# Edge-end rows of x1 by a store and an indirect DMA instead of one-hot products, in a two-layer graph kernel

## The chip, the cores and the metric

The kernel runs on one core of one Trainium2 chip. The metric is the device time of one execution, in microseconds (us), taken as the median of several runs. The core has TensorE (PE), VectorE (DVE), ScalarE (ACT), GpSimd (POOL) and SyncE (SP), which here only issues DMAs; they are ordered among each other by semaphores alone.

## The reference, cut to what matters

```python
# x: (16, 512, 128), adj: (512, 512); 256 edges with ends src, dst
def layer0(x):                        # 8 Euler steps on a dense graph
    h = einsum('bnd,ed->bne', x, fc_in_w) + fc_in_b
    w_eff = w * clip(d, 0, 1) @ w.T
    for _ in range(8):
        ax = einsum('nm,bmd->bnd', adj, h)
        h = h + (sigmoid(alpha)[:, None]*0.5*(ax - h) + h @ w_eff - h + x) / 8
    return h
def layer1(H):                        # attention over edges, 4 heads of 32
    Xq, Xv = H @ W_lin.T, H @ W_val.T # by head
    e = einsum('behd,hd->beh', leaky_relu(Xq[:, src] + Xq[:, dst], 0.2), a)
    e = e + log(adj[src, dst] + 1e-8)
    attn = softmax of e over the edges with the same src
    Y = segment_sum(attn * Xv[:, dst], src)
    return Y @ W_out.T
x1  = layernorm(x + layer0(x))
out = layernorm(x1 + layer1(x1))
```

## The kernel before, in words

The batch of 16 is worked in CHUNKS = 4 chunks of CB = 4 elements. A chunk's rows (512 nodes) are NT = 4 tiles of 128 partitions, its columns 4 x 128 = 512 = W. The 8 Euler steps are one polynomial of degree 8 in the graph matrix, worked baby step, giant step: `baby` (L650) multiplies x by the first and second power of the matrix (results in the PSUM banks `left`), `rights` (L662) by the nine weight matrices (bank `yps`), and `giant` (L673) by the third power, once for the s tiles (`s_tile`) and once for the out tiles (`out_tile`). Every f32 operand is split into a high and a low fp32r part: ScalarE copies the high part out of PSUM (`baby_hi`, `xt_copy`, `y_copy`, `gather_hi`), VectorE subtracts it for the low one (`baby_lo`, `xt_lo`, `y_split`, `gather_lo`), and TensorE does three products for one. `turn_x` (L644) transposes x of one batch element with four f32 transposes.

Every engine runs its own program: a `body(0)` with all the setup, a loop over chunks 1 to 3 (`chunks`, L248), and a tail. The loop body of chunk c computes layer 0 of chunk c and, between its pieces, layer norm 1, layer 1 and layer norm 2 of chunk c - 1. The order on each engine is written out by hand: that of TensorE is L731 to L882, of VectorE L1179 to L1323, of ScalarE L483 to L569, of GpSimd L346 to L377, of SP L296 to L301. Nothing reorders the instructions of an engine.

Layer norm k (1 or 2): VectorE adds (`out_add` L1118 for x1, `z_add` L1124 for r2), takes the `stats` (L1129) and `moments` (L1134); GpSimd makes the reciprocal root (`rsqrt`, L333); ScalarE applies it (`normalise`, L433), and VectorE tile 3 of norm 1 (L1143). x1 of chunk c - 1 is done in the first quarter of the iteration.

Layer 1 wants x1 at both ends of each edge, features on partitions. `x1_copy` (L442) and `x1_split` (L1151) split x1 into x1h and x1l (tiles `sh` and `sl`); `gather` (L684) multiplies them for one batch element by the one-hot matrix `pick` (columns 0 to 255: src row plus dst row; 256 to 511: dst row), eight products of 512 columns into bank att[b % 2]. Then come `lin` (L688), which gives q (into tt) and v (into vv), `leaky`, `scores` (four f32 products), the softmax on 16 rows (`softmax_max` L1160, `exponential`, `softmax_sum` L1168), `attention` (L700), `attend_values`, `av_copy` with its low part on GpSimd (L374, tile avl), `u_tile` (L709) and `z_sums` (L718). tt and vv are the lower and the upper half of tile `tv`, as is r2, from which the output is stored; `tv_free` tells that the store has landed. GpSimd also splits the next x for the baby products (`split_x`, L323), all of it in order with the rest. The two banks `att` serve turn_x, gather, lin, scores, attention, u_tile and z_sums in turn.

The tail (chunk 3's layer 1) has its own gather (L888 to L898) with the same one-hot matrix.

Of the kernel before, what the change touches and what calls it, by code (L numbers as in the profile page):

```python
# [35 lines left out]
P = 128  # L36
# [9 lines left out]
def graph_kernel(nc, x, adj, alpha, w, d, fc_w, fc_b, W_lin, W_val, a, W_out, src, dst, out):  # L46
# [22 lines left out]
    with ctx:  # L69
# [48 lines left out]

        x1h, x1l = sh, sl
# [29 lines left out]
        a_edge = small[:, 44:46]  # L149
        log_c = small[:, 46:48]  # L150
# [78 lines left out]
        stored = sem("stored")  # L229
        tv_free = sem("tv_free")  # L230
# [28 lines left out]
        def _(sp):  # L259
# [45 lines left out]
        def _(pool):  # L305
# [39 lines left out]

            def body(c, attend):  # L346
# [32 lines left out]
            def x1_split(cc, t):  # L379

                pool.wait_ge(x1_hi, NT * cc + t + 1)
# [15 lines left out]
        def _(act):  # L397
# [85 lines left out]
            def body(c, attend):  # L483
# [24 lines left out]
                else:  # L508

                    act.wait_ge(left_ready, LEFT_JOBS * c)  # L510
                    normalise(0, c - 1, 0, x1)
                    x1_copy(c - 1, 0)
# [6 lines left out]
                    x1_copy(c - 1, 2)  # L519
                    x1_copy(c - 1, 3)  # L520
                baby_hi(c, 1, 1)
                baby_hi(c, 1, 2)
                if head:

                    act.wait_ge(w_turned, 2)
                    act.activation(wh[:, :, :].rearrange("p i e -> p (i e)"), att[0][:, 0:3 * D], ACT.Copy).then_inc(w_hi, 1)
                if attend:
                    gather_hi(c - 1, 0, att[0][:, :], gh[:, 0, :])
                    gather_hi(c - 1, 1, att[1][:, :], gh[:, 1, :])
                y_copy(c, 0, 0)  # L530
                y_copy(c, 0, 1)
                if attend:
                    lin(c - 1, 0, *att)
                baby_hi(c, 2, 1)
                xt_copy(c, 2)
                if attend:

                    gather_hi(c - 1, 2, att[0][:, :], gh[:, 0, :])
                    gather_hi(c - 1, 3, att[1][:, :], gh[:, 1, :])
                baby_hi(c, 2, 2)  # L540
                if attend:
                    lin(c - 1, 1, *att)
                y_copy(c, 1, 0)
                if attend:
                    exponential(c - 1)
                y_copy(c, 1, 1)
                xt_copy(c, 3)
                baby_hi(c, 3, 1)
# [5 lines left out]
                if attend:  # L554
                    for p in range(2):
                        av_copy(c - 1, p)
                y_copy(c, 2, 0)
                y_copy(c, 2, 1)
                if attend:
                    for t in range(ET):  # L560
                        u_hi(c - 1, t)
                y_copy(c, 3, 0)
                y_copy(c, 3, 1)
# [30 lines left out]
        def _(pe):  # L594
# [136 lines left out]
            def body(c, attend):  # L731
# [41 lines left out]
                if head:  # L773
# [30 lines left out]
                if head:  # L804
                    pe.wait_ge(rows_copied, 1)
# [581 lines left out]
```

## Time and profile before

| | us |
|---|---|
| median of 3 runs | 448.29 (448.13 to 450.29) |
| span of the profiled execution | 446.7 |
| TensorE busy, 2041 products | 415.1 |
| VectorE busy | 255.4 |
| ScalarE busy | 157.1 |
| GpSimd busy | 88.0 |

Busy time tells how long an engine had an instruction running; it doesn't tell whether it set the time of a stage. For that the chain of waits is read: it goes back from the last instruction, at each step to what released it. In a timeline, the bracket behind a row gives the idle time ahead of it and who ended it. A line number can be a helper's: nearly all accumulated products carry L600, so they are told apart by their tiles.

### The profile page before, as it was taken

What the parts mean: (1) busy time and instruction counts of PE and PEld (TensorE: products, weight loads), DVE (VectorE), ACT (ScalarE), POOL (GpSimd) and SP (SyncE); (2) the same over time, 40 slices, a digit from 0 to 9 for tenths busy, and PEclk for the clock granted to TensorE, in tenths of its full rate; (3) what the DMA queues carried; (4) which work ended last, traced back from release to release, by engine and by line L of the source; (5) the groups of instructions that cost most, each with busy time, mean ns of one, the idle gap of its engine ahead of it and who ended that gap; (6) DMA issues with size and microseconds to landing.
All of it is one profiled execution on the core that took longest, in us unless ns stands there. A gap on an engine that the chain in (4) does not pass through costs nothing.

```text
span 446.7 us, 5943 instructions
## 1 busy us (share of the span) xinstructions
PE 415.1 (93%) x2041; PEld 354.6 (79%) x2041; DVE 255.4 (57%) x718; ACT 157.1 (35%) x328; POOL 88.0 (20%) x133
## 2 busy tenths in 40 slices
PE   1899999999999999999999999999999999997490
PEld 1777899897888888988888789888798898875380
DVE  5958656424766337367763382577623845785635
ACT  4322311311244323213853323147633231465012
POOL 2401030100062000103730002038400020280005
PEclk9999999999999999999999999999999999999857
DMA  7100000300000003001100030002000000020003
GB/s 213 28 2 0 1 0 1 95 1 1 0 1 1 1 0 96 0 1 47 47 0 0 0 94 0 0 23 70 0 0 0 0 0 0 10 85 0 1 0 94
DMA packets 20064, 10.24 MB, mean 23 GB/s; under 512 B 2256, under 2 KB 19536, under 8 KB 20048
## 3 DMA queue, kind: packets, MB, share of 16 engines
q1 hardware_dynamic: 18880, 9.90, 7.6%
q10 hardware_dynamic: 1104, 0.13, 0.2%
q8 instruction: 9, 0.15, 0.1%
q14 instruction: 7, 0.06, 0.0%
q0 software_dynamic: 64, 0.00, 0.0%
HBM read 5.84 MB, written 4.19 MB: 22 GB/s over the span
## 4 chain that ended last, share of the span: by engine, by line
PE 87%; DVE 5%; POOL 3%; ACT 2%; DMA 1%; issue 1%; ACTq 0%; DVEq 0%; POOLq 0%
PE yps L600 29%; PE left L659 19%; PE left L681 17%; PE att L600 16%; POOL rstd L342 2%; PE att L647 2%; DMA small<-in_L_gnn_fc_in_b_dram 1%; ACT tv L438 1%; PE yps L613 1%; DVE y2l L1201 1%; DVE p1l L980 1%; PE att L785 0%; DVE st L1131 0%; DVE smg L1174 0%; PE att L636 0%
## 5 line engine op out<-in xcount | busy, mean ns | idle before, releaser
L600 PE MATMUL yps<-rh,kth 128*128 128x384 f32 x192 | 65.5, 341 | 0.0
L600 PE MATMUL yps<-rh,ktl 128*128 128x384 f32 x192 | 64.3, 335 | 0.0
L600 PE MATMUL yps<-rl,kth 128*128 128x384 f32 x192 | 64.2, 335 | 0.0
L1084 DVE TENSOR_TENSOR y2l<-yps,y2h 128x256 fp32r<-128x256 f32 x32 | 13.5, 422 | 71.5 <-ACT y L454 71.4
L1076 DVE TENSOR_TENSOR ktl<-left,kth 128x512 fp32r<-128x512 f32 x32 | 22.0, 687 | 32.8 <-ACT kth L431 32.3
L453 ACT ACTIVATE y2h<-yps 128x256 fp32r<-128x256 f32 x32 | 12.3, 385 | 77.0 <-PE yps L600 77.0
L600 PEld LDWEIGHTS yps<-rh,kth 128*128 128x128 f32 x192 | 36.1, 188 | 2.2 <-DVE y L1086 1.3
L600 PEld LDWEIGHTS yps<-rl,kth 128*128 128x128 f32 x192 | 36.1, 188 | 0.3
L600 PEld LDWEIGHTS yps<-rh,ktl 128*128 128x128 f32 x192 | 36.0, 188 | 0.0
L339 POOL TENSOR_TENSOR moment<-moment,eps 128x8 f32<-128x8 f32 (+1 forms) x20 | 6.0, 302 | 151.2 <-DVE moment L1140 151.2
L431 ACT ACTIVATE kth<-left 128x512 fp32r<-128x512 f32 x32 | 19.1, 597 | 47.2 <-PE left L659 47.2
L342 POOL TENSOR_TENSOR rstd<-moment,nhalf 128x8 f32<-128x8 f32 (+1 forms) x20 | 29.3, 1464 | 2.5 <-POOL moment L340 0.5
L374 POOL TENSOR_TENSOR avl<-tv,avh 128x512 fp32r<-128x512 f32 x6 | 7.6, 1290 | 112.1 <-ACT avh L477 112.1
L566 ACT ACTIVATE sh<-y 128x512 fp32r<-128x512 f32 x16 | 10.1, 632 | 47.1 <-DVE y L1093 47.1
L659 PE MATMUL left<-p1h,xh 128*128 128x512 f32 x64 | 25.8, 402 | 0.4 <-DVE p1l L980 0.4
L659 PE MATMUL left<-p2h,xh 128*128 128x512 f32 x64 | 25.4, 397 | 0.0
L681 PE MATMUL left<-sh,p3h 128*128 128x512 f32 x64 | 25.3, 395 | 0.0
L681 PE MATMUL left<-y2h,p3h 128*128 128x512 f32 x64 | 25.0, 391 | 0.0
L659 PE MATMUL left<-p1h,xl 128*128 128x512 f32 x64 | 25.0, 391 | 0.0
L659 PE MATMUL left<-p1l,xh 128*128 128x512 f32 x64 | 25.0, 390 | 0.0
L681 PE MATMUL left<-sh,p3l 128*128 128x512 f32 x64 | 25.0, 390 | 0.0
L659 PE MATMUL left<-p2h,xl 128*128 128x512 f32 x64 | 24.9, 390 | 0.0
(285 smaller groups left out, 992.5 us busy)
## 6 DMA issues: line engine op xcount, KB each, us to landing
xraw<-in_x_dram SPq DMA_DIRECT2D x16, 256.0 KB, 3.9
out_dram<-tv SPq DMA_DIRECT2D x16, 256.0 KB, 2.3
x<-in_adj_dram SPq DMA_DIRECT2D x4, 256.0 KB, 4.6
tv<-in_L_gnn_src_dram SPq DMA_DIRECT2D x1, 128.0 KB, 6.3
tv<-in_L_gnn_dst_dram SPq DMA_DIRECT2D x1, 128.0 KB, 4.2
y<-in_L_gnn_w_dram ACTq DMA_DIRECT2D x1, 64.0 KB, 4.3
y<-in_L_gnn_fc_in_w_dram ACTq DMA_DIRECT2D x1, 64.0 KB, 5.1
y<-in_L_gnn_W_lin_dram SPq DMA_DIRECT2D x1, 64.0 KB, 3.7
```

What stands on the lines that cost most here:

```text
L339: pool.tensor_tensor(var, var, eps[:, 0:n, :], ALU.add).then_inc(ln_fixed[k], n)
L342: pool.tensor_tensor(rstd[:, k, ts, :], var, nhalf[:, 0:n, :], ALU.pow).then_inc(ln_rstd[k], n)
L374: pool.tensor_tensor(avl[:, 2 * p:2 * p + 2, :], vv[:, 2 * p:2 * p + 2, :], avh[:, 2 * p:2 * p + 2, :].bitcast(F32), ALU.subtract).then_in ...
L431: act.activation(kth[:, b % 2, j, :], left[(j - 1) % 2][:, :], ACT.Copy).then_inc(left_hi, 1)
L453: act.activation(y2h[:, 2 * p:2 * p + 2, b * D:(b + 1) * D], ps[:, :, 2 * D:3 * D], ACT.Copy)
L566: act.activation(sh[:, t, :], y1[:, t, :], ACT.Copy).then_inc(s_hi, 1)
L600: mm = pe.matmul(out_ap, l, r, start=(i == 0), stop=(i == len(todo) - 1))
L647: mm = pe.transpose(xt_bank(b)[:, t * P:(t + 1) * P], xraw[:, t, b * D:(b + 1) * D], ident[:, :])
L659: mm = pe.matmul(ps[:, :], l, r, start=(m == 0 and i == 0), stop=(m == NT - 1 and i == 2))
L681: mm = pe.matmul(ps[:, :], l, r, start=(m == 0 and i == 0), stop=(m == NT - 1 and i == 2))
L1076: dve.tensor_tensor(ktl[:, b % 2, j, :], left[(j - 1) % 2][:, :], kth[:, b % 2, j, :].bitcast(F32), ALU.subtract).then_inc(left_free, 1)
L1084: dve.tensor_tensor(y2l[:, rows, cols], ps[:, :, 2 * D:3 * D], y2h[:, rows, cols].bitcast(F32), ALU.subtract)
```

## The change

In the loop, the 32 one-hot products of an iteration go, with the copies and splits of x1 that fed them. Instead SP stores the four tiles of normalised x1 to a DRAM tensor x1_rows of 512 rows of 2 KB (`store_x1`); GpSimd waits for all four stores and for tv_free, then issues four indirect DMAs (`gather_ends`): for each of two tiles of 128 edges the src rows, to the odd quarters of tv, and the dst rows, to tiles 0 and 1 of sl. It adds the dst rows to the src rows (`add_ends`). Both stand in GpSimd's order ahead of `split_x(c, 3)`. TensorE turns the rows with 16 f32 transposes of 128x128 (`turn_ends`), so that att[b % 2] has what `gather` left there. The row numbers ends_u are made once in body(0) by one small VectorE copy. The tail keeps its one-hot gather; only three of its semaphore counts change.

The steps of attention are put later on TensorE, ScalarE and VectorE. On TensorE: the first two turned batch elements after baby(2, 2), lin 0 between rights(1, 0) and rights(1, 1), the third with turn_x 2 after rights(1, 1), the fourth after baby(3, 1), lin 1 after baby(3, 2), scores and turn_x 3 between the two rights 2, attention after both rights 3, u_tile between s_tile 1 and 2, z_sums 0 and 1 between s_tile 2 and 3, z_sums 2 and 3 after s_tile 3. ScalarE and VectorE follow that order. The hunks below are cut; the ones left out move the matching ScalarE and VectorE steps.

```diff
+        x1_rows = nc.dram_tensor("x1_rows", [N, W], F32, kind="Internal").ap()
+        def both_rows(t):
+            return tv[:, (2 * t + 1) * W:(2 * t + 2) * W]
+        def dst_rows(t):
+            return sl[:, t, :].bitcast(F32)
...
+        ends_u = small[:, 48:52].bitcast(U32).rearrange("p (t s) -> p t s", t=ET)
...
+            def store_x1(cc):
+                for t in range(NT):
+                    if t == NT - 1:
+                        sp.wait_ge(ln_dve[0], cc + 1)
+                    else:
+                        sp.wait_ge(ln_done[0], (NT - 1) * cc + t + 1)
+                    sp.dma_start(x1_rows[t * P:(t + 1) * P, :], x1[:, t, :]).then_inc(x1_stored, 16)
             reload_x(1)
             with sp.Fori(1, CHUNKS - 1) as c:
+                store_x1(c - 1)
                 reload_x(c + 1)
                 store(c - 1)
+            store_x1(CHUNKS - 2)
             store(CHUNKS - 2)
             store(CHUNKS - 1, True)
...
+            def gather_ends(cc):
+                pool.wait_ge(x1_stored, 16 * NT * (cc + 1))
+                pool.wait_ge(tv_free, cc + 1)
+                for t in range(ET):
+                    for s, rows in enumerate((both_rows(t), dst_rows(t))):
+                        pool.indirect_dma_start(rows, None, x1_rows, bass.IndirectOffsetOnAxis(
+                            ap=ends_u[:, t, s:s + 1], axis=0)).then_inc(ends_landed[t], 16)
+            def add_ends(cc):
+                for t in range(ET):
+                    pool.wait_ge(ends_landed[t], 32 * (cc + 1))
+                    pool.tensor_tensor(both_rows(t), both_rows(t), dst_rows(t), ALU.add).then_inc(ends_added, 1)
...
+                if attend:
+                    gather_ends(c - 1)
+                    add_ends(c - 1)
                 split_x(c, 3)
...
-                    act.wait_ge(left_ready, LEFT_JOBS * c)
                     normalise(0, c - 1, 0, x1)
-                    x1_copy(c - 1, 0)
                     baby_hi(c, 0, 1)
                     normalise(0, c - 1, 1, x1)
                     baby_hi(c, 0, 2)
-                    x1_copy(c - 1, 1)
                     xt_copy(c, 1)
                     normalise(0, c - 1, 2, x1)
...
+                baby_hi(c, 2, 1)
+                if head:
+                    xt_copy(c, 2)
+                baby_hi(c, 2, 2)
                 if attend:
                     gather_hi(c - 1, 0, att[0][:, :], gh[:, 0, :])
                     gather_hi(c - 1, 1, att[1][:, :], gh[:, 1, :])
...
                 if attend:
+                    lin(c - 1, 1, *att)
+                y_copy(c, 2, 0)
+                if attend:
+                    xt_copy(c, 3)
+                    exponential(c - 1)
+                y_copy(c, 2, 1)
+                y_copy(c, 3, 0)
+                y_copy(c, 3, 1)
+                if attend:
                     for p in range(2):
...
                 for t in range(NT):
                     act.wait_ge(left_free, LEFT_JOBS * c + S_JOB + t + 1)
                     act.activation(sh[:, t, :], y1[:, t, :], ACT.Copy).then_inc(s_hi, 1)
+                    if attend and t == 1:
+                        for i in range(ET):
+                            u_hi(c - 1, i)
                 if attend:
                     for t in range(NT):
                         normalise(1, c - 1, t, r2)
...
-            def gather(cc, b):
+            def turn_ends(cc, b):
                 cols = slice(b * D, (b + 1) * D)
-                accumulate(att[b % 2][:, :], [(x[:, t, cols], pick[:, t, :]) for t in range(NT) for x in (x1h, x1l)]).then_inc(g_ready, 1)
+                for s, rows in enumerate((both_rows, dst_rows)):
+                    for t in range(ET):
+                        mm = pe.transpose(att[b % 2][:, s * E + t * P:s * E + (t + 1) * P], rows(t)[:, cols], ident[:, :])
+                mm.then_inc(g_ready, 1)
...
-                if attend:
-                    pe.wait_ge(xt_free, CB * c + 2)
-                    pe.wait_ge(x1_lo, NT * c)
-                    gather(c - 1, 0)
-                    gather(c - 1, 1)
                 rights(c, 0, 0)
...
-                if attend:
-                    lin(c - 1, 0, gh, gl, att)
                 baby(c, 2, 1, p1h, p1l)
                 if head:
                     pe.wait_ge(rows_copied, 1)
-                else:
-                    pe.wait_ge(v_copied, 2 * c - 1)
-                    pe.wait_ge(q_leaky, 2 * c - 1)
-                turn_x(c, 2)
-                if attend:
-                    gather(c - 1, 2)
-                    pe.wait_ge(xt_free, CB * c + 3)
-                    gather(c - 1, 3)
+                    turn_x(c, 2)
                 baby(c, 2, 2, p2h, p2l)
                 if attend:
-                    lin(c - 1, 1, gh, gl, att)
+                    pe.wait_ge(xt_free, CB * c + 2)
+                    pe.wait_ge(ends_added, ET * c)
+                    turn_ends(c - 1, 0)
+                    turn_ends(c - 1, 1)
...
                 if attend:
-                    scores(c - 1, att[0][0:BH, 0:E])
+                    lin(c - 1, 0, gh, gl, att)
...
+                else:
+                    pe.wait_ge(v_copied, 2 * c - 1)
+                    pe.wait_ge(q_leaky, 2 * c - 1)
+                    turn_x(c, 2)
+                    turn_ends(c - 1, 2)
                 baby(c, 3, 1, p1h, p1l)
+                if attend:
+                    pe.wait_ge(xt_free, CB * c + 3)
+                    turn_ends(c - 1, 3)
                 baby(c, 3, 2, p2h, p2l)
-                pe.wait_ge(xt_free, CB * (c + 1))
...
                 else:
-                    attention(c - 1, *att)
+                    lin(c - 1, 1, gh, gl, att)
                 rights(c, 2, 0)
+                if attend:
+                    scores(c - 1, att[0][0:BH, 0:E])
+                    pe.wait_ge(v_copied, 2 * c)
+                    turn_x(c, 3)
...
                     turn(1, BABY)
-                else:
-                    u_tile(c - 1, 0)
-                    u_tile(c - 1, 1)
                 rights(c, 3, 0)
                 rights(c, 3, 1)
...
                 else:
-                    z_sums(c - 1, 0, att[0][:, :])
-                    z_sums(c - 1, 1, att[1][:, :])
+                    pe.wait_ge(xt_free, CB * (c + 1))
+                    attention(c - 1, *att)
...
+                else:
+                    u_tile(c - 1, 0)
+                    u_tile(c - 1, 1)
                 s_tile(c, 2)
+                if attend:
+                    z_sums(c - 1, 0, att[0][:, :])
+                    z_sums(c - 1, 1, att[1][:, :])
+                s_tile(c, 3)
                 if attend:
                     pe.wait_ge(z_sum, NT * c + 1)
                     z_sums(c - 1, 2, att[0][:, :])
-                s_tile(c, 3)
-                if attend:
                     pe.wait_ge(z_sum, NT * c + 2)
                     z_sums(c - 1, 3, att[1][:, :])
...
                 else:
                     xt_lo(c, 0)
-                    x1_split(c - 1, 0, x1h, x1l, x1_lo)
                     baby_lo(c, 0, 1)
                     baby_lo(c, 0, 2)
                     normalise(0, c - 1, 3, x1)
-                    x1_split(c - 1, 1, x1h, x1l, x1_lo)
                     xt_lo(c, 1)
-                    x1_split(c - 1, 2, x1h, x1l, x1_lo)
-                    x1_split(c - 1, 3, x1h, x1l, x1_lo)
...
                 else:
-                    leaky(c - 1, 1, att[0])
+                    gather_lo(c - 1, 0, att[0][:, :], gh[:, 0, :], gl[:, 0, :])
+                    gather_lo(c - 1, 1, att[1][:, :], gh[:, 1, :], gl[:, 1, :])
                 y_split(c, 1, 0, attend)
                 if attend:
-                    softmax_max(c - 1, att[0][0:BH, 0:E])
-                    softmax_sum(c - 1)
+                    leaky(c - 1, 0, att[0])
                 y_split(c, 1, 1, attend)
...
                 y_split(c, 2, 0, attend)
+                if attend:
+                    xt_lo(c, 3)
+                    softmax_max(c - 1, att[0][0:BH, 0:E])
                 y_split(c, 2, 1, attend)
...
-                if attend:
+                else:
+                    softmax_sum(c - 1)
...
                     z_add(c - 1, 0, att[0][:, :])
                     z_add(c - 1, 1, att[1][:, :])
                     stats(1, c - 1, 0, r2[:, 0, :])
-                s_add(c, 0)
-                    stats(1, c - 1, 1, r2[:, 1, :])
-                s_split(c, 0)
-                s_add(c, 1)
...
                     z_add(c - 1, 3, att[1][:, :])
+                    stats(1, c - 1, 1, r2[:, 1, :])
+                    moments(1, c - 1, 0, 2)
+                    stats(1, c - 1, 2, r2[:, 2, :])
                     stats(1, c - 1, 3, r2[:, 3, :])
                     moments(1, c - 1, 2, 2)
                 if head:
```

## Rows read from the trace of the kernel before

**Rows 1.** The page: busy time, share of the span, instructions of each engine.
```profile
PE 415.1 (93%) x2041; PEld 354.6 (79%) x2041; DVE 255.4 (57%) x718; ACT 157.1 (35%) x328; POOL 88.0 (20%) x133
```
**Rows 2.** Busy time by stretch: an iteration; 11.5 us in it. Last: clock, DMA, GB/s.
```profile
206.24:296.86 90.62, 90.49 (x453) 78.00 (x453) 50.92 (x136) 36.76 (x79) 20.09 (x26) 1.00 0.08 23
229.09:240.60 11.51, 11.51 (x59) 10.57 (x60) 3.89 (x8) 3.56 (x8) 1.91 (x2) 1.00 0.00 0
```
**Rows 3.** Chain of waits in the second iteration: start, length, engine, tile, line.
```profile
218.03 10.93 PE left L659 x48
229.09 3.91 PE att L600 x16
...
243.39 0.44 PE att L647 x4
243.83 3.70 PE att L600 x16
...
254.75 1.83 PE att L600 x8
```
**Rows 4.** Timeline of ScalarE in the tail: start, length, line, tiles.
```profile
393.70 3.19 ACT L438 ACTIVATE tv<-tv,shift,rstd 128x128 f32<-128x128 f32 x8 [2.69 <-POOL shift L344]
...
396.79 0.62 ACT L448 ACTIVATE y2h<-x 128x512 fp32r<-128x512 f32 x1
```
**Rows 5.** Groups of TensorE, shapes apart: the gather products in the loop.
```profile
L600 PE MATMUL att<-pick,sh 128*128 128x512 f32 x48 | 19.3, 402 | 0.4
```
**Rows 6.** Timelines of TensorE and VectorE where iteration 1 ends.
```profile
205.17 0.39 PE L600 MATMUL att<-gh,onesrc 128*128 128x512 f32 x1
...
205.37 0.69 DVE L1093 TENSOR_TENSOR y<-left,y 128x512 f32<-128x512 f32 x1 [0.50 <-PE left L681]
206.76 0.69 DVE L1097 TENSOR_TENSOR sl<-y,sh 128x512 fp32r<-128x512 f32 x1 [0.70 <-ACT sh L566]
...
208.09 0.87 DVE L1131 BATCH_NORM_STATS2 st<-tv 128x6 f32<-128x128 f32 x4
209.11 0.65 DVE L1140 BATCH_NORM_AGGREGATE moment<-st 128x2 f32<-128x6 f32 x8 [0.15 <-DVE st L1131]
209.89 0.69 DVE L1121 TENSOR_TENSOR x<-left,y 128x512 f32<-128x512 f32 x1
```
**Rows 7.** GpSimd and ScalarE there; last, GpSimd's avl group (busy, mean ns).
```profile
200.42 0.75 POOL L339 TENSOR_TENSOR moment<-moment,eps 128x8 f32<-128x8 f32 x1 [20.00 <-DVE moment L1140]
...
203.34 0.20 POOL L344 TENSOR_TENSOR shift<-moment,rstd 128x8 f32<-128x8 f32 x1
209.90 0.20 POOL L339 TENSOR_TENSOR moment<-moment,eps 128x8 f32<-128x8 f32 x1 [6.37 <-DVE moment L1140]
...
212.50 3.19 ACT L438 ACTIVATE tv<-tv,shift,rstd 128x128 f32<-128x128 f32 x8 [2.69 <-POOL shift L344]
215.71 1.28 ACT L427 ACT_TABLE_LOAD   x1
...
L374 POOL TENSOR_TENSOR avl<-tv,avh 128x512 fp32r<-128x512 f32 x6 | 7.6, 1290 | 112.1 <-ACT avh L477 112.1
```
**Rows 8.** DMA issues: tiles, engine, count, KB each, median us to landing.
```profile
xraw<-in_x_dram SPq DMA_DIRECT2D x16, 256.0 KB, 3.9
out_dram<-tv SPq DMA_DIRECT2D x16, 256.0 KB, 2.3
...
small<-in_adj_dram,small POOLq DMA_INDIRECT x2, 2.5
```
**Rows 9.** Timeline of GpSimd: the two indirect DMAs of body(0).
```profile
58.54 1.23 POOL L368 DMA_INDIRECT small<-in_adj_dram,small  x1 [22.86 <-DVE small L1015]
60.08 0.95 POOL L368 DMA_INDIRECT small<-in_adj_dram,small  x1 [0.30 <-issue]
```
**Rows 10.** Timeline of VectorE: first and last instruction of the softmax, second iteration.
```profile
256.62 0.41 DVE L1162 TENSOR_TENSOR sme<-att,logrow 16x256 f32<-16x256 f32 x1 [0.39 <-PE att L600]
...
263.38 0.42 DVE L1177 TENSOR_TENSOR attn_l<-sme,attn_h 16x256 fp32r<-16x256 f32 x1
```

More of the change, by code:

```diff
@@ L526, in body @@
                     act.activation(wh[:, :, :].rearrange("p i e -> p (i e)"), att[0][:, 0:3 * D], ACT.Copy).then_inc(w_hi, 1)
+                y_copy(c, 0, 0)
+                y_copy(c, 0, 1)
+                baby_hi(c, 2, 1)
+                if head:
+                    xt_copy(c, 2)
+                baby_hi(c, 2, 2)
                 if attend:
@@ L529, in body @@
                     gather_hi(c - 1, 1, att[1][:, :], gh[:, 1, :])
-                y_copy(c, 0, 0)
-                y_copy(c, 0, 1)
+                y_copy(c, 1, 0)
                 if attend:
                     lin(c - 1, 0, *att)
-                baby_hi(c, 2, 1)
-                xt_copy(c, 2)
+                y_copy(c, 1, 1)
                 if attend:
+                    xt_copy(c, 2)
                     gather_hi(c - 1, 2, att[0][:, :], gh[:, 0, :])
+                else:
+                    xt_copy(c, 3)
+                baby_hi(c, 3, 1)
+                if attend:
                     gather_hi(c - 1, 3, att[1][:, :], gh[:, 1, :])
-                baby_hi(c, 2, 2)
-                if attend:
-                    lin(c - 1, 1, *att)
-                y_copy(c, 1, 0)
-                if attend:
[L545 to L548, printed above, removed]
                 baby_hi(c, 3, 2)
@@ L554, in body @@
                 if attend:
+                    lin(c - 1, 1, *att)
+                y_copy(c, 2, 0)
+                if attend:
+                    xt_copy(c, 3)
+                    exponential(c - 1)
[3 more added lines that the diff above has]
+                if attend:
                     for p in range(2):
                         av_copy(c - 1, p)
-                y_copy(c, 2, 0)
-                y_copy(c, 2, 1)
-                if attend:
[L560 to L563, printed above, removed]
                 for t in range(NT):
@@ L842, in body @@
                 else:
-                    attention(c - 1, *att)
+                    lin(c - 1, 1, gh, gl, att)
                 rights(c, 2, 0)
+                if attend:
+                    scores(c - 1, att[0][0:BH, 0:E])
+                    pe.wait_ge(v_copied, 2 * c)
+                    turn_x(c, 3)
                 rights(c, 2, 1)
@@ L1239, in body @@
                     edge_onehots()
[L1240 to L1241 removed]
                 baby_lo(c, 2, 1)
[L1243 to L1246 removed]
+                if head:
+                    xt_lo(c, 2)
                 baby_lo(c, 2, 2)
@@ L1263, in body @@
                     stage(ROW(1), BABY, u012[:, :, 0:BABY])
-                xt_lo(c, 3)
+                    xt_lo(c, 3)
+                else:
+                    xt_lo(c, 2)
+                    gather_lo(c - 1, 2, att[0][:, :], gh[:, 0, :], gl[:, 0, :])
                 baby_lo(c, 3, 1)
+                if attend:
+                    gather_lo(c - 1, 3, att[1][:, :], gh[:, 1, :], gl[:, 1, :])
                 baby_lo(c, 3, 2)
@@ L1268, in body @@
                     u_copy(1)
+                else:
+                    leaky(c - 1, 1, att[0])
+                y_split(c, 2, 0, attend)
                 if attend:
-                    for p in range(2):
-                        attend_values(c - 1, p, att[p][:, :])
-                y_split(c, 2, 0, attend)
+                    xt_lo(c, 3)
+                    softmax_max(c - 1, att[0][0:BH, 0:E])
                 y_split(c, 2, 1, attend)
@@ L1280, in body @@
                     ins.then_inc(log_rep_ready, 1)
-                if attend:
-                    for t in range(ET):
-                        u_lo(c - 1, t)
+                else:
+                    softmax_sum(c - 1)
                 y_split(c, 3, 0, attend)
@@ L1287, in body @@
                     u_copy(2)
+                else:
+                    for p in range(2):
+                        attend_values(c - 1, p, att[p][:, :])
+                s_add(c, 0)
+                s_split(c, 0)
+                s_add(c, 1)
+                s_split(c, 1)
+                if head:
+                    dve.wait_ge(log_row_ready, 1)
+                    dve.tensor_copy(logrow[:, :], att[0][0:BH, 0:E])
+                else:
+                    for t in range(ET):
+                        u_lo(c - 1, t)
+                s_add(c, 2)
+                s_split(c, 2)
                 if attend:
@@ L1291, in body @@
                     stats(1, c - 1, 0, r2[:, 0, :])
-                s_add(c, 0)
-                if attend:
-                    stats(1, c - 1, 1, r2[:, 1, :])
-                s_split(c, 0)
-                s_add(c, 1)
-                if attend:
-                    moments(1, c - 1, 0, 2)
-                s_split(c, 1)
-                if head:
-                    dve.wait_ge(log_row_ready, 1)
-                    dve.tensor_copy(logrow[:, :], att[0][0:BH, 0:E])
-                s_add(c, 2)
-                if attend:
-                    z_add(c - 1, 2, att[0][:, :])
-                s_split(c, 2)
-                if attend:
-                    stats(1, c - 1, 2, r2[:, 2, :])
                 s_add(c, 3)
```

28 lines of the change are left out of this document (10 added, 18 removed).

## The prediction

> **What bounds the kernel now.** I read the page first: TensorE is busy 93% of the span, VectorE 57%, ScalarE 35%, GpSimd 20% [rows 1]. An average over the program can hide a stage, so next came the busy time by stretch. One loop iteration, from the first product of an out_tile group to the next, is 90.62 us with 90.49 of TensorE busy at the full granted clock of 2.4 GHz; all three iterations are alike (90.62 to 90.64) [rows 2]. The chain of waits then has only TensorE in it through an iteration, apart from one 0.13 us pause ahead of the first gathers (228.96 to 229.09) [rows 3]. So in the loop TensorE's instructions are the time, and whatever leaves them comes off until another engine is late. The tail is another matter: its chain runs through layer norm 2 of chunk 2 on ScalarE and GpSimd and then layer norm 1 of chunk 3; the copy of x1's tile 0 starts right behind those activations [rows 4].
>
> **What is removed.** Each iteration has two groups of 16 gather products, 3.91 and 3.70 us [rows 3]; the trace has 96 such products in the loop, 48 on each half of x1 (one row stands for the two) [rows 5]. That is 7.61 us, and the 0.13 us pause (it waited for the last split of x1) goes too: 7.74. Four x1 copies on ScalarE and four splits on VectorE go as well; neither engine bounds the loop, so they count only as a slightly earlier x1.
>
> **What is added on TensorE.** 16 transposes of 128x128 f32 data, the same form as the four of turn_x, which take 0.44 us together [rows 3]: 4 x 0.44 = 1.76. Bounds from below and above: 0.11 each at that pitch, 0.23 at the pitch of a 512-column product (3.70 / 16), but turn_x is the same form, so I take 0.11. Net 7.74 - 1.76 = 5.98 an iteration, 17.94 over three.
>
> **Is the new path hidden?** Let T be the end of s_tile(3) (205.17 in the trace, [rows 6]). In the new order TensorE does z_sums 2 and 3 (1.82), out_tile 0 (2.72), turn_x (0.44) and out_tile 1: it is at out_tile 2 at T+7.70. From there out_tiles 2 and 3 (5.44), turn_x (0.44), four babies (10.93), rights 0 (6.26) and two babies (5.46): it wants the gathered rows at T+36.2 plus the stalls found below (0.9), T+37.1.
> x1 by then: GpSimd's two layer norm 2 steps (3.1 then 2.57 us, [rows 7]) end at T+11.1, split_x and two layer norm 1 steps follow, and ScalarE, behind eight plus eight layer norm 2 activations, a table load and xt_copy (T+16.8), normalises tiles 0, 1, 2 between its baby_hi copies. Tiles 2 and 3 are ready at about T+23.8. A store of 256 KB lands 2.3 us after issue [rows 8]; with SP's two issues (about 0.5) the last is in DRAM at T+26.7. SP has nothing late queued behind these waits: the x reload is due after turn_x(3), T+59, and the out store before it lands at about T+17.4, which also frees tv for the gather.
> GpSimd then issues four indirect DMAs. The two of before take 1.23 and 0.95 us, starts 1.54 apart [rows 9], so the fourth starts at T+30.9. No row shows an indirect DMA of 256 KB. Its landing lies between 2.5 us (the tiny ones) and 3.9 (a 256 KB load by SP) [rows 8]; I take 3.9, the row of its size: T+34.8. The second add is an instruction like avl's (1.29, [rows 7]): T+36.1. TensorE comes at T+37.1, so the path is hidden, with 1.0 us to spare; with the shorter landing 2.4. Of the issue cost, the low end is 0.95 (all 1.2 us earlier), the high end is open.
> By the Trainium skill, DMA: Bandwidth & Descriptors, section Anatomy of one DMA, a DMA of GpSimd takes about 2.0 us plus its bytes at 436 GB/s: 2.6 for 256 KB, an estimate, between the two landings of the trace, that would put the adds' end at T+34.8 and the sum where it is.
> Behind GpSimd's waits stands split_x(3), whose user is baby(3,1). It ends at T+38; baby(3,1) is at T+46.5: hidden, until the path is 8 us late.
>
> **What is late next.** Three stalls come out of the new order.
> (a) On VectorE, between s_split(3) (T+1.6) and out_add(0) there are now two z_adds, three stats and two moments groups where there were one of each: 0.7 + 2 x 0.8 + 0.7 = 3.0 more. out_add(0), at T+4.7 before [rows 6], starts at T+7.7 and ends at T+8.4. TensorE's out_tile 2 needs that bank from T+7.70: 0.75 with the hand-over. Before there was 1.4 us of cover. This holds for iterations 2 and 3; in the first no layer norm 2 is pending.
> (b) ScalarE's layer norm 2 activations end at T+14.9, not T+10.4, since the first norm 2 step now waits for moments at T+5.3 and the second stands behind it. With the table load and xt_copy [rows 7] its baby_hi(0,1) ends at T+19.2 and VectorE frees the bank at T+19.9; baby(1,1) wants it at T+19.8: 0.15. Again iterations 2 and 3.
> (c) The softmax. scores (1.83) end at T+58.7, behind them xt_lo(3). VectorE's softmax_max starts at T+60.7, takes 2.3, then the exponential 0.45, y_copy(2,1) and y_split(2,1) (to T+64.9), softmax_sum 4.4: T+69.3. These are the durations from 256.62 to 263.80 [rows 10]. TensorE is at attention after rights(3,1), at T+68.6, where before four baby groups stood between. Wait 0.85 with the hand-over, in all three iterations. The rest of attention (values, avl on GpSimd, T+74.6) is in time for u_tile at T+76.
> Sum of stalls: 2 x (0.75 + 0.15) + 3 x 0.85 = 4.35. Each is a difference of two long paths; none is below zero, and each could be 1 us more.
>
> **The tail.** It starts from T of iteration 3. z_sums 2 has moved behind T, so T itself is 0.91 earlier once more. But the tail's chain hangs on layer norm 2 of chunk 2, as in (b): norm activations end at T+14.8 instead of T+10.4, and the copy of x1's tile 0, the split on GpSimd and the two rsqrt behind it follow 4.2 us later [rows 4]. Cost 4.2; bounds 3 (the delay of the moments alone) and 5.
>
> **The sum** against the profiled execution: 446.7 - 17.94 + 4.35 - 0.91 + 4.2 = 436.4. The median of the runs, 448.29, is 1.6 above that span: 438.0.
>
> **The rivals.**
> 1. The stalls are not there (a path of mine is 1 us too long each time) and only the tail is paid: 448.29 - 17.94 - 0.91 + 4.2 = 433.6. For it: each stall is under 1 us. Against: three separate ones.
> 2. The gather is late. Each of the four issues is held up by one VectorE instruction of 0.69 us beside it [rows 6]: 2.8 us on the path, 1.8 beyond cover in iterations 2 and 3, about 0.5 in the first (its x1 comes earlier): 442, and up to 445 where landing is 1.3 us longer too. The cover is only 1.0, which speaks for it; that VectorE is busy for just 3.89 of 11.51 us in the stretch where GpSimd issues speaks against a contention [rows 2]. The Trainium skill, SBUF — State Buffer, section SBUF: two separate sides, says that VectorE in a two-port mode keeps GpSimd from writing its DMA descriptors; that would be this rival, and the rows of before show no case of it.
> 3. The other side, slower: an indirect DMA of 2 KB rows costs GpSimd 3.3 us, not 1.3, four times in series. 8 us on the path, 7 beyond cover in iterations 2 and 3 and 5.5 in the first: 438 + 19.5 = 457.5. From 2.6 us an issue (5.3 on the path) the change is slower by over 0.5%. Against it: the issue rows carry one descriptor row per partition already, 128 of them.
> 4. It removes less than it says: the new transposes cost 0.23 each, 1.9 us more an iteration: 443.8. Against: turn_x.
>
> **How the numbers follow.** 0.5%, 2.24 us, is about what a measurement of this kernel can tell from no change. Chances: forecast (436 to 441) 0.55, rival 1 (to 433) 0.15, rival 2 (441 to 445) 0.12, rival 4 0.05 (443.8), a gather later than rival 2 has it but short of rival 3 (446.1 to 450.5) 0.05; rival 3 0.08. Faster 0.87, same 0.05, slower 0.08. The range 433.0 to 444.5 takes in rivals 1, 4 and most of 2 and leaves some 0.17 out.
>
> **What the profile will show.** Right: iterations of 85.5, 86.4 and 86.4 us; TensorE idle at attention (released by VectorE's attn_l), at out_tile 2 (by out_add) and not at the first turned ends; four indirect DMAs of some 1.2 us; 96 fewer 512-column products, 48 transposes. Wrong: a wait of TensorE on GpSimd's add at turn_ends, a GpSimd row of 2 us or more for an issue, baby(3,1) waiting for split_x, or a tail no longer than before from T.

## The result and the profile after

The changed kernel takes **437.86 us** (median of 4 runs, 437.03 to 438.49) against 449.0 of the kernel before in runs beside it (448.13 to 450.29): a ratio of **0.974** (95% interval 0.971 to 0.977). Forecast were 438.0. The profiled execution has a span of 435.5 us against 446.7.

The page of the changed kernel: busy time, a queue, and the DMA issues of the new path (tiles, engine, count, KB each, median us to landing).
```profile
PE 399.1 (92%) x1993; PEld 342.6 (79%) x1993; DVE 246.4 (57%) x707; ACT 148.7 (34%) x316; POOL 104.3 (24%) x151
...
q0 software_dynamic: 1024, 3.15, 2.4%
...
x_rows<-x SPq DMA_DIRECT2D x12, 256.0 KB, 2.0
...
tv<-x_rows,small POOLq DMA_INDIRECT x6, 3.5
sl<-x_rows,small POOLq DMA_INDIRECT x6, 3.5
```
Against [rows 1] TensorE has 48 instructions and 16.0 us of busy time less: 96 gather products out, 48 transposes in. GpSimd has 18 more, 12 indirect DMAs and 6 adds.

Busy time by stretch: one iteration, from 1.0 us behind the end of s_tile(3) to the same point of the next iteration, as in [rows 2] (where out_tile 0 begins there; here two z_sums still stand ahead of it), then ten microseconds of body(0). Columns: stretch, length, PE, PEld, DVE, ACT, POOL busy, clock, DMA share, GB/s.
```profile
201.31:287.40 86.09, 85.14 (x438) 73.81 (x437) 47.92 (x132) 33.84 (x75) 25.65 (x32) 1.00 0.16 49
56.00:66.00 10.00, 10.00 (x47) 9.51 (x46) 3.36 (x24) 1.40 (x5) 4.09 (x4) 0.83 0.00 0
```
The iteration is 4.53 us shorter than in [rows 2], and TensorE idles in 0.95 us of it, where it had 0.13 in [rows 2]. The chain of waits through it, start, length, engine, tile and line (L640 is accumulate, L728 turn_ends, L687 turn_x, L699 baby, L721 giant, L1166 out_add):
```profile
208.05 0.70 DVE x L1166
208.75 0.04 issue
208.79 5.75 PE left L721 x24
214.54 0.44 PE att L687 x4
214.98 10.91 PE left L699 x48
225.89 6.26 PE yps L640 x36
...
237.64 0.87 PE att L728 x8
238.51 3.15 PE yps L640 x18
...
246.61 0.44 PE att L728 x4
...
249.81 0.44 PE att L728 x4
...
269.32 0.35 issue
269.67 1.18 PE att L640 x8
```
The gathers of [rows 3] (3.91 and 3.70) have become 0.87 and 2 x 0.44. Nothing stands ahead of them: the products before run on into them. Two pauses are new: out_tile 2 behind out_add(0), and 0.35 ahead of attention. TensorE's waits, over the whole program (what is waited for, us in total, times, longest):
```profile
PE yps L939 <- POOL y2l L423: 2.3, 1, 2.3
PE left L721 <- DVE x L1166: 2.0, 3, 0.9
...
PE att L640 <- issue: 1.0, 3, 0.3
```
No row here names add_ends. The path itself, in the third iteration, on GpSimd's timeline:
```profile
312.67 1.11 POOL L376 DMA_INDIRECT tv<-x_rows,small  x1 [4.03 <-DMA x_rows<-x]
314.08 0.95 POOL L376 DMA_INDIRECT sl<-x_rows,small  x1 [0.30 <-issue]
315.33 0.95 POOL L376 DMA_INDIRECT tv<-x_rows,small  x1 [0.30 <-issue]
316.59 0.95 POOL L376 DMA_INDIRECT sl<-x_rows,small  x1 [0.30 <-issue]
317.56 1.30 POOL L382 TENSOR_TENSOR tv<-tv,sl 128x512 f32<-128x512 f32 x1
320.09 1.28 POOL L382 TENSOR_TENSOR tv<-tv,sl 128x512 f32<-128x512 f32 x1 [1.24 <-DMA sl<-x_rows,small]
```
The last add ends at 321.37. In the chain TensorE turns the ends at 323.67, so the path has 2.3 us to spare; 2.1 in each of the other two iterations.

T, the end of s_tile(3) (205.17, [rows 6]), gives the ledger. Its values are 115.61, 205.17, 295.79 and 386.36 before, 117.12, 200.28, 286.35 and 372.38 after (the first of each is the end of body(0), where out_tile 0 of the first iteration starts). From T to T the three iterations save 6.40, 4.55 and 4.54: **15.49**. The part before the loop is 1.51 later and the tail 2.8 longer (60.3 to 63.1): 15.49 - 1.51 - 2.8 = 11.2 = 446.7 - 435.5.

### The profile page after: what moved, and what is told of

It reads as the page before. It is cut to its first block, busy times and chain, and to the rows that moved or that the text cites. A ratio compares the mean times of both kernels' runs of the same rounds, so it can differ in the third digit from the quotient of the medians.

```text
span 435.5 us, 5857 instructions
## 1 busy us (share of the span) xinstructions
PE 399.1 (92%) x1993; PEld 342.6 (79%) x1993; DVE 246.4 (57%) x707; ACT 148.7 (34%) x316; POOL 104.3 (24%) x151
## 3 DMA queue, kind: packets, MB, share of 16 engines
q0 software_dynamic: 1024, 3.15, 2.4%
## 4 chain that ended last, share of the span: by engine, by line
PE 82%; DVE 8%; POOL 3%; ACT 3%; DMA 1%; issue 1%; ACTq 0%; DVEq 0%; POOLq 0%
PE yps L640 29%; PE left L699 20%; PE left L721 15%; PE att L640 11%; POOL rstd L365 2%; DVE st L1176 2%; PE att L687 2%; ACT tv L479 1%; DMA small<-in_L_gnn_fc_in_b_dram 1%; PE att L728 1%; DVE tv L1171 1%; DVE moment L1185 1%; PE yps L653 1%; DVE y2l L1246 1%; DVE p1l L1024 1%
## 5 line engine op out<-in xcount | busy, mean ns | idle before, releaser
L640 PE MATMUL yps<-rh,kth 128*128 128x384 f32 x192 | 65.9, 343 | 0.0
L640 PE MATMUL yps<-rh,ktl 128*128 128x384 f32 x192 | 64.7, 337 | 0.0
L640 PE MATMUL yps<-rl,kth 128*128 128x384 f32 x192 | 64.7, 337 | 0.0
L640 PEld LDWEIGHTS yps<-rh,kth 128*128 128x128 f32 x192 | 36.5, 190 | 0.7 <-issue 0.2
L640 PEld LDWEIGHTS yps<-rl,kth 128*128 128x128 f32 x192 | 36.5, 190 | 0.5
L640 PEld LDWEIGHTS yps<-rh,ktl 128*128 128x128 f32 x192 | 36.3, 189 | 0.0
L362 POOL TENSOR_TENSOR moment<-moment,eps 128x8 f32<-128x8 f32 (+1 forms) x20 | 4.1, 203 | 121.1 <-DVE moment L1185 121.1
L365 POOL TENSOR_TENSOR rstd<-moment,nhalf 128x8 f32<-128x8 f32 (+1 forms) x20 | 28.3, 1417 | 2.5 <-POOL moment L363 0.5
L721 PE MATMUL left<-sh,p3h 128*128 128x512 f32 x64 | 25.7, 401 | 2.0 <-DVE x L1166 2.0
L699 PE MATMUL left<-p1h,xh 128*128 128x512 f32 x64 | 25.7, 402 | 1.0 <-DVE p1l L1024 1.0
L699 PE MATMUL left<-p2h,xh 128*128 128x512 f32 x64 | 25.7, 402 | 0.0
L721 PE MATMUL left<-y2h,p3h 128*128 128x512 f32 x64 | 25.6, 401 | 0.0
L479 ACT ACTIVATE tv<-tv,shift,rstd 128x128 f32<-128x128 f32 x48 | 18.8, 481 | 19.6 <-POOL shift L367 19.6
L699 PE MATMUL left<-p1h,xl 128*128 128x512 f32 x64 | 25.1, 392 | 0.0
L721 PE MATMUL left<-sh,p3l 128*128 128x512 f32 x64 | 25.0, 391 | 0.0
L699 PE MATMUL left<-p1l,xh 128*128 128x512 f32 x64 | 25.0, 391 | 0.0
```

What stands on the lines that cost most here:

```text
L365: pool.tensor_tensor(rstd[:, k, ts, :], var, nhalf[:, 0:n, :], ALU.pow).then_inc(ln_rstd[k], n)
L479: ins = act.activation(tiles[:, t, cols], (tiles[:, t, cols] if bank is None else bank[:, cols]), ACT.Identity, bias=shift[:, k, t, b:b + ...
L640: mm = pe.matmul(out_ap, l, r, start=(i == 0), stop=(i == len(todo) - 1))
L699: mm = pe.matmul(ps[:, :], l, r, start=(m == 0 and i == 0), stop=(m == NT - 1 and i == 2))
L721: mm = pe.matmul(ps[:, :], l, r, start=(m == 0 and i == 0), stop=(m == NT - 1 and i == 2))
```

## The experiments

All medians below are of 4 to 6 runs, each ratio is against the kernel before on the same chip.

**No path.** Stores, indirect DMAs and adds are left out, and so is TensorE's wait for them; the transposes stay.
```diff
             with sp.Fori(1, CHUNKS - 1) as c:
-                store_x1(c - 1)
                 reload_x(c + 1)
...
-                if attend:
-                    gather_ends(c - 1)
-                    add_ends(c - 1)
                 split_x(c, 3)
...
-                    pe.wait_ge(ends_added, ET * c)
                     turn_ends(c - 1, 0)
```


> The changed kernel with the new path left out: no stores of x1, no indirect DMAs, no adds, and TensorE turns whatever lies in tv and sl without waiting, so layer 1 of chunks 0 to 2 is computed from other data than x1's edge rows. My theory: the path is hidden, by 2.1 to 2.3 us in each iteration, so nothing changes: 437.9 us, within 0.5. Rival: the path costs something although TensorE doesn't wait for it (shared ports, DMA beside the products, split_x(3) late): then this kernel is 1 to 3 us faster, 435 to 437.

Measured: 437.93 us (437.11 to 438.71), ratio 0.977 [0.972, 0.981]. From the first T to the last is 255.3 us here and 255.26 in the changed kernel. The path costs nothing that can be measured: it is hidden in all three iterations, its DMA traffic included. The rival had 435 to 437.

**How much cover?** Two, then four adds of 128x512 on GpSimd ahead of the indirect DMAs, 1.30 us each, make the path about 2.6 and 5.3 us longer. The last line below is in the changed kernel too; nothing waits for that count.
```diff
                 pool.wait_ge(tv_free, cc + 1)
+                for i in range(4):
+                    pool.tensor_tensor(tv[:, 0:W], x1[:, 0, :], x1[:, 1, :], ALU.add).then_inc(idle_step, 1)
+                    pool.wait_ge(idle_step, 4 * cc + i + 1)
                 pool.sem_inc(ends_turn, 1)
```


> The changed kernel with two more adds of 128x512 on GpSimd ahead of the four indirect DMAs, about 1.3 us each: 2.6 us later rows. My theory: TensorE's cover is 2.1 to 2.3 us, so each iteration loses 0.3 to 0.6, some 1.5 us in all: 439.4. If the path set the time already: 2.6 x 3 = 7.8 us more, 445.7. If the cover were far larger than I read: 437.9.

Measured: 440.13 us (438.11 to 442.25), ratio 0.982 [0.976, 0.987]. TensorE's waits of this kernel have one row more:
```profile
PE att L732 <- POOL tv L386: 1.9, 3, 0.7
```
2.6 us more path gave waits of some 0.65, so the cover is 2.0. From the first T to the last this execution is 2.6 us longer than the changed kernel's, for 1.9 of waits: the eight transposes behind each wait take 1.09 us for 0.87, with the granted clock at 1.00. This is the add_ends wait that the prediction named as the sign of a late path, and it is there when the path is made late.

> The same with four more adds, 5.3 us later rows. My theory: 3.0 to 3.2 us beyond cover in each of three iterations, 9.5 us more: 447.4, about the time of the kernel before. This is the point from which a dearer indirect DMA would have eaten the gain. Rival (the path bounds already): 15.9 more, 453.8.

Measured: **452.91 us** (451.7 to 456.28), ratio 1.012 [1.006, 1.018]. TensorE's waits:
```profile
PE att L732 <- POOL tv L386: 9.7, 3, 3.4
```
The wait is 3.2 us each time, which is 5.3 less the cover, but the time is 5.5 us above the 447.4 expected. The chain shows where, in the third iteration, and the stretches of the same part show the granted clock (columns as above):
```profile
335.34 1.97 PE att L732 x8
337.31 4.87 PE yps L644 x18
342.17 1.39 PE att L644 x6
```
```profile
335.34:337.31 1.97, 1.97 (x9) 1.97 (x10) 0.19 (x1) 0.60 (x1) 1.76 (x2) 0.50 0.00 0
337.31:342.17 4.86, 4.86 (x19) 4.86 (x19) 1.19 (x2) 0.60 (x1) 0.00 (x0) 0.62 0.00 0
342.17:350.00 7.83, 7.83 (x45) 7.06 (x44) 3.34 (x7) 3.50 (x8) 0.00 (x0) 1.00 0.00 0
```
Behind the wait TensorE has a granted clock of 0.50, the 1.2 GHz level, through the eight transposes (1.97 us for the 0.87 of the changed kernel) and part of the next 18 products (4.87 for 3.15), and then 1.00 again. Over the three iterations the transposes take 1.97, 1.09 and 1.97, the products 3.72, 4.69 and 4.87: 2.4 and 3.8 us more than in the changed kernel. In the second iteration the transposes take what they take behind the short waits above, and the clock falls only in the products. 9.7 of waits and 6.2 of slower work, some 5.5 of it by the clock and 3 x 0.22 as behind the short waits, make 15.9. The span of the changed kernel without its slower body(0) is 435.5 - 1.5 = 434.0, this one's 450.1: 16.1. So a microsecond of these waits costs 1.6 us, where in the kernel with two more adds it cost 1.3 (2.56 for 1.9).

**The path without the new order.** Attention, the turned ends and the linear maps go back to where the kernel before had them; the path stays.
```diff
+                if attend:
+                    pe.wait_ge(xt_free, CB * c + 2)
+                    pe.wait_ge(ends_added, ET * c)
+                    turn_ends(c - 1, 0)
+                    turn_ends(c - 1, 1)
                 rights(c, 0, 0)
                 rights(c, 0, 1)
+                if attend:
+                    lin(c - 1, 0, gh, gl, att)
...
-                    turn_ends(c - 1, 2)
...
-                    turn_ends(c - 1, 3)
```


> The kernel before with the new path alone: stores, indirect DMAs and transposes in place of the one-hot products, but turned ends, lin, scores and attention stay at their old, early places. My theory: TensorE comes to the turned ends at about T+24 (T is the end of s_tile(3)) and the rows are there at about T+34, so each iteration stalls some 9 us and then loses nothing elsewhere: 449 - 18 + 3 x 9 = 458, slower than before by 2%. Rival: the order is only a cover for small delays and TensorE finds x1's rows early: 431 to 435.

Measured: **471.57 us** (470.99 to 473.55), ratio 1.051 [1.046, 1.055]. TensorE's waits, and the chain in the second iteration:
```profile
PE att L724 <- POOL tv L382: 28.9, 3, 9.7
...
PE att L724 <- DVE ktl L1112: 3.4, 3, 1.1
```
```profile
247.40 1.27 POOL tv L382
248.67 0.04 issue
248.71 1.97 PE att L724 x8
250.68 7.56 PE yps L636 x36
```
TensorE stands 9.6 us before each first pair of turned ends and 1.1 before the next. The clock is lower behind each wait here too: the eight transposes take 1.97 each time, and the 36 products 6.65, 7.56 and 7.98, where 36 of that tile take 6.26 in the changed kernel: 3.3 and 3.4, together 6.7. Add a body(0) that ends 3.6 later than before (a group of 24 products near its end starts at 106.67 for 103.05), at a granted clock of 0.69 between 56 and 66 us. 446.7 - 17.94 + 32.3 + 6.7 + 3.6 = 471.4, measured span 471.8. The 458 expected had the first waits (9 for 9.6) and nothing else of this. The late places of the turned ends and of what follows them are what makes the path free; without it the same saving turns into a loss of 23.2 us (471.57 against 448.41).

**The order without the path.** The one-hot products come back, at the new places.
```diff
-            def turn_ends(cc, b):
+            def gather(cc, b):
                 cols = slice(b * D, (b + 1) * D)
-                for s, rows in enumerate((both_rows, dst_rows)):
-                    for t in range(ET):
-                        mm = pe.transpose(att[b % 2][:, s * E + t * P:s * E + (t + 1) * P], rows(t)[:, cols], ident[:, :])
-                mm.then_inc(g_ready, 1)
+                accumulate(att[b % 2][:, :], [(x[:, t, cols], pick[:, t, :]) for t in range(NT) for x in (x1h, x1l)]).then_inc(g_ready, 1)
```


> The other half of the change alone: the one-hot products, copies and splits of the kernel before, at the new, later places, with attention late; no DMA path. My theory: the order by itself is a cost, the stalls at out_tile 2 (0.9 in two iterations) and at attention (0.4 in three) and a tail 2.8 to 3.4 us longer, less the z_sums that moved: 1.8 + 1.2 + 3.1 - 0.9 = 5 us more than the kernel before, 453.5, ratio 1.011. The iterations should be 91.0 and 91.9 us long. Rival: part of the gain of the change is the order's (the pause of 0.13 us and waits that the trace doesn't show): ratio 0.995 to 1.0.

Measured: 453.37 us (450.68 to 454.16), ratio **1.009** [1.006, 1.013]. The chain of its second iteration:
```profile
241.36 3.63 PE att L640 x16
...
253.08 1.83 PE att L640 x8
...
257.63 1.81 PE att L640 x8
...
278.47 0.35 issue
278.81 1.18 PE att L640 x8
```
The gathers take 3.63 + 1.83 + 1.81 = 7.27 and stand where the transposes (0.87 + 2 x 0.44 = 1.75) stand in the changed kernel: 5.52 less, and the iterations are 91.5 (expected were 91.9 here) and 86.04 us, 5.46 apart. The pauses at attention and at out_tile 2 and the longer tail (63.5) are all here, without path or transposes: they belong to the order. The order by itself costs 4.7 us (453.37 against 448.67 on its chip). With 1.009 for the order and 0.974 for the whole change, the replaced products are worth the 3.5% between them, some 16 us.

**The same kernel again**, to see what an execution does by itself.

> The changed kernel once more, for comparison with the three below on one chip: 437.9 us, ratio 0.974 to 0.976. Its body(0) ran 1.5 us longer in the first profile, with a granted clock of 0.83 between 56 and 66 us. If that belongs to the change, it is in this profile too; if it comes and goes with the execution, the stretch may be at 1.00 here.

Measured: 437.0 us (436.68 to 438.52), ratio 0.972 [0.969, 0.975]. Its stretch of body(0) is:
```profile
56.00:66.00 10.00, 10.00 (x55) 9.39 (x54) 4.76 (x28) 1.61 (x5) 4.08 (x4) 1.00 0.00 0
```
Clock 1.00 here, 0.83 in the first profile of the same kernel, so the 1.51 us before the loop are no part of the change. The span is only 0.4 shorter (435.1 for 435.5), since in this execution the clock fell in the tail, 0.84 from 390 to 395 us, and the tail takes 64.2 for 63.1.

**Out_tile 2's wait.** Statistics 1 go ahead of s_add(3), moments 0 and 1 between s_add(3) and s_split(3), so that less stands between s_split(3) and out_add(0), and layer norm 2 starts earlier.
```diff
+                    stats(1, c - 1, 1, r2[:, 1, :])
                 s_add(c, 3)
+                if attend:
+                    moments(1, c - 1, 0, 2)
                 s_split(c, 3)
...
-                    stats(1, c - 1, 1, r2[:, 1, :])
-                    moments(1, c - 1, 0, 2)
```


> The changed kernel with two steps of VectorE put earlier: stats of tile 1 ahead of s_add(3) and moments of tiles 0 and 1 between s_add(3) and s_split(3), where VectorE sits idle 0.70 us for ScalarE's copy. My theory of stall (a) and of the tail: out_add(0) starts 0.8 to 0.9 us earlier and TensorE doesn't wait at out_tile 2 (0.7 twice), and GpSimd's first layer norm 2 step starts 3.5 us earlier, so that layer norm 2 of chunk 2 ends 1.5 us earlier in the tail: 3 us faster than the changed kernel, 434.9. Rival (the tail hangs on layer norm 1 of chunk 3 alone): 1.4 us, 436.5.

Measured: 435.22 us (433.76 to 435.59), ratio 0.966 [0.964, 0.969]. The row of out_add is gone from TensorE's waits, the iteration is 85.15 us (0.9 less than the 86.04 of the repeat), and the tail's wait is shorter, 1.5 for 2.3:
```profile
PE yps L939 <- POOL y2l L423: 1.5, 1, 1.5
```
Both theories hold. The loop gives 1.8, and TensorE's last gather of the tail starts at T+19.8 for T+21.2 in the changed kernel, 1.4 earlier for 1.5 expected. Two stretches at a lower clock hide part of it: ten products near the end of the tail take 4.1 us for 3.3, which leaves 0.5 of the 1.4, and body(0) has 0.85 between 56 and 66 us. So the median is 1.8 below the repeat's, for 3 expected.

**Attention's wait.** VectorE takes the first step of the softmax ahead of xt_lo(3).
```diff
-                    xt_lo(c, 3)
                     softmax_max(c - 1, att[0][0:BH, 0:E])
+                    xt_lo(c, 3)
```


> The changed kernel with softmax_max ahead of xt_lo(3) on VectorE, since VectorE idles 1.6 us there for xt_copy(3) while the scores are ready. My theory of stall (c): attn is ready 1.7 us earlier and the wait ahead of attention (0.35 us idle, some 0.5 with the restart) goes, in three iterations: 1.0 to 1.5 us faster, 436.6. Rival: xt_lo(3), now later, becomes the wait of rights(3,0): no gain or 1 us lost.

Measured: 436.4 us (434.75 to 438.63), ratio 0.971 [0.967, 0.974]. The medians alone don't tell it from the repeat (437.0); the trace does: the iteration is 85.66 on the mean, 0.4 less, and the issue row at attention is gone. From the first T to the last it is 1.1 us shorter, as expected.

**Both orders together.**

> The two together. The stalls are at different places, so the gains add up: 4.0 to 4.5 us faster than the changed kernel, 433.6. Rival: TensorE comes earlier to the turned ends and meets the gather there, which eats up to 1 us: 434.6.

Measured: **434.22 us** (431.5 to 435.08), ratio 0.963 [0.960, 0.967]. It beats the kernel before by 3.7% and the changed kernel, on the same chip, by 0.6% (434.22 / 437.0). The iteration is 84.77 us; [rows 2]'s 90.62 less the forecast 5.98 is 84.64. Between the medians lie 2.8 us, for 4.0 to 4.5 expected; that is the figure of its rival, 434.6, but the rival's wait at the turned ends isn't there. From the first T to the last the kernel is 2.9 shorter than the changed one and the tail 0.9, but body(0) ends 3.1 later than in the repeat, at a clock of 0.71. The six executions are two at 431.5 and 431.7 and four at 434.2 to 435.1. Attention starts without a pause:
```profile
260.34 9.38 PE yps L640 x54
269.71 1.14 PE att L640 x8
```

## Why the prediction came out as it did

The mechanism held, and some of its terms missed. That 438.0 and 437.86 agree to 0.1 is luck: against 449.0 the saving is 11.1 us for 10.3 forecast, and in the changed kernel the median lies 2.4 above the span of the profiled execution, not 1.6.

**TensorE is the time in the loop.** Right. With both pauses removed the iteration was 84.77 against 84.64 worked out from instruction counts.

**Removed 7.74, added 1.76.** The transposes cost 0.11 each, as taken, which ends rival 4. The removal stands: 7.27 of products at full pace in the late places, and the rest is the pause and the slower first products of the early place.

**The path is hidden.** The conclusion holds (no path: 437.93), the cover of 1.0 us was too small: the runs show 2.0 to 2.3. The first issue stood at T+26.3 for a forecast T+26.7, the store landed in 2.0 for 2.3, the landing took 3.5 for 3.9, and the adds ended at T+35.0 for T+36.1, while TensorE came at T+37.3 for T+37.1. The prediction put 4.2 us between the first issue and the fourth, where three times its pitch of 1.54 is 4.6; it was 3.9. Rival 2 is refuted, as none of the 12 issues was held up by 0.7 us. VectorE beside the four issues shown above:
```profile
312.59 0.69 DVE L1121 TENSOR_TENSOR ktl<-left,kth 128x512 fp32r<-128x512 f32 x1 [1.90 <-ACT kth L472]
315.80 0.42 DVE L1129 TENSOR_TENSOR y2l<-yps,y2h 128x256 fp32r<-128x256 f32 x1 [2.51 <-ACT y L495]
```
The issue at 315.33 took 0.95 with one of them beside it, as did the one at 314.08 with none. The first issue took 1.11 beside the longer one, in all three iterations: at most 0.16 can be due to it, and as the first of body(0) was also the longer one (1.23, [rows 9]), that stays open. The lock that the Trainium skill describes (SBUF — State Buffer, section SBUF: two separate sides) does not show in these issues; no trace tells whether these VectorE instructions ran in a two-port mode, so its rule isn't tested by them.
By the Trainium skill, DMA: Bandwidth & Descriptors, section Anatomy of one DMA, the landing would be 2.6 us, an estimate; these indirect DMAs took 3.5. The measurement decides, and the time is the same with either, as both lie within the cover.

**Stall (a), out_tile 2 behind out_add(0), 0.75.** Right in place and cause. The first product waits 0.60 in the second iteration and 0.57 in the third, and the 24 products take 5.75, where the kernel with both orders has 8.21 for 36 of them, 5.47 for 24: nearly 0.9 together, and taking the stall away gave 0.9. As forecast it is in two iterations; the third wait of the row, the longest (0.9), is in the tail, beside its chain.

**Stall (b), baby(1,1), 0.15.** Did not occur: those 48 products take 10.91 us as before. It was the smallest difference of two long paths, and one instruction of GpSimd's norm step at 0.20 instead of 0.75 was enough to undo it. VectorE freed the bank at T+19.0 in the third iteration, for a forecast T+19.9; TensorE wanted it at T+20.0.

**Stall (c), attention behind the softmax, 0.85 each.** Right in place, mis-sized: 0.35 of pause, and 0.4 gained when it was removed. The softmax ended at T+69.3 as forecast (269.56 in the second iteration); it was TensorE that came later, at T+69.0 for T+68.6. The profile puts the pause down to issue and names no releaser; that it is the softmax is shown by the run with softmax_max first. The sum of stalls is thus 2 x 0.9 + 3 x 0.4 = 3.0, not 4.35, and the iterations were 83.2, 86.1 and 86.0 for 85.5, 86.4 and 86.4 (counted from T to T, so that the moved z_sums are in the first; 83.5 by the prediction's terms on that count).

**The tail, +4.2.** Right in cause, as the run with layer norm 2 earlier shows, mis-sized: +2.8. The timelines of ScalarE and TensorE in the tail of the changed kernel:
```profile
380.47 6.28 ACT L479 ACTIVATE tv<-tv,shift,rstd 128x128 f32<-128x128 f32 x16 [6.53 <-POOL shift L367]
386.65 0.61 ACT L489 ACTIVATE y2h<-x 128x512 fp32r<-128x512 f32 x1
...
393.62 0.50 PE L939 MATMUL yps<-pick,y2h 128*128 128x512 f32 x1 [1.04 <-DVE y2l L1198]
```
The copy of x1's tile 0 starts at T+14.3 against T+10.4 in [rows 4], 3.8 later for a forecast 4.2. TensorE's last gather of the tail starts at T+21.2; before it did at 404.23, T+17.9: 3.4 later. From there to the statistics of the last layer norm it is 30.2 before and 29.65 after, and nearly all of that lies in the ten products ahead of them (3.8 and 3.3 us, seven and four of them at the slower pace), where the granted clock was 0.61 on the mean before and 0.72 after.

**Before the loop, 0 in the sum.** Measured +1.5, by the clock of one execution. That and the over-sized terms nearly cancel: by the ledger, 1.0 more saved from T to T and 1.4 less in the tail stand against 1.5, which is why 436.4 forecast and 435.5 measured lie so near each other. The repeat has no slower body(0) but a slower tail, and so a span of 435.1.

**The rivals' prices were wrong.** The prediction put the turn to slower by 0.5% at 5.3 us more on the path, with a wait costing its own length. By its own terms that is 438.0 + 2 x 4.3 + 2.8 = 449.4, only 0.25% above 448.29 (and the upper end of rival 2 is 446, three landings of 1.3 on 442, not 445). The run with that length has 2 us of cover where 1.0 was assumed, and should have been no slower than before by that count; it was 1.2% slower, since each wait was followed by slower work, most of it at the lower clock. The price of a late gather was 1.6 times waits of 3.2 us and 1.3 times waits of 0.65, not 1.0.

## What to carry to other kernels

Where one engine's instructions are the stage, moving work off it pays its full length only if the slower replacement has somewhere to hide, so look first for the consumers that can stand later: here the new order alone cost 1%, the new gather at its old place 5%, and the two together gain 2.6%. Ask then what the new order makes late by less than a microsecond. Both such pauses here went away by swapping a few VectorE instructions. The plan had named them both, with a third that did not occur; the list of waits gave their sizes.

## What the runs showed of the hardware

- **A wait of TensorE costs more than itself.** A wait of 3.2 us was followed, in the third iteration, by a granted clock of 0.50 in eight transposes and of 0.62 on the mean in the next 18 products, and 9.7 us of such waits brought 6.2 us of slower work. Waits of 0.65 us brought 0.2 each at a clock of 1.00, and the pauses of 0.60 and 0.35 us in the changed kernel left its iteration at 1.00.
- **The clock also drops with TensorE fully busy.** In 56 to 66 us of body(0) TensorE is busy for all 10 us, and yet the granted clock was 0.83 in one execution, 1.00 in a second of the same kernel, and 0.71 in the kernel with both orders. Products of two columns and of one (8 and 18 of them, from 52.6 to some 56 us) stand just ahead of the stretch in all of these. Why the clock falls in some executions only was not settled.
- **An indirect DMA of 2 KB rows** costs GpSimd 0.94 to 1.11 us to issue, and the next one starts 0.30 behind its end; the small ones of [rows 9] took 1.23 and 0.95, with the same 0.30 between them. It lands in 3.5 us.
